# Group norms: the reciprocal deviation by a square root on ACT and a Newton step on DVE

## The edit

The variance of all 32 groups goes to ACT, which takes the square root in every partition (`gn_deviation`). DVE takes the reciprocal r of it, and makes one Newton step, r * (1.5 - 0.5 * v * r * r), whose last operation writes `gn_rstd` with each group's value doubled. The eight copies, POOL's power and the spreading matmul are gone. The centring of the first two tiles stands behind these operations in DVE's order. ACT loads the table of its square root by a dummy operation at the start of each layer, and in a triangle layer that of its sigmoid behind the square root.

```diff
-                base = 6 * l
+                base = 9 * l
...
-                for k in range(QUARTERS):
-                    last = dve.tensor_copy(gn_s[32 * k:32 * k + 32, 7, 0:GPQ], gn_s[32 * k:32 * k + 32, 5, GPQ * k:GPQ * (k + 1)])
-                last.then_inc(gn_var, 1)
                 mean = gn_s[:, 2, :].unsqueeze(2).to_broadcast([P, GROUPS, 2])
...
+                dve.wait_ge(gn_deviation, l + 1)
+                step(dve.reciprocal(gn_s[:, 7, :], gn_s[:, 6, :]), 7)
+                step(dve.tensor_tensor(gn_s[:, 0, :], gn_s[:, 7, :], gn_s[:, 7, :], ALU.mult), 8)
+                step(dve.scalar_tensor_tensor(out=gn_s[:, 1, :], in0=gn_s[:, 0, :], scalar=-0.5, in1=gn_s[:, 5, :],
+                                              op0=ALU.mult, op1=ALU.mult), 9)
+                dve.scalar_tensor_tensor(out=gn_rstd[:].rearrange("p (g e) -> p g e", e=2),
+                                         in0=gn_s[:, 1, :].unsqueeze(2).to_broadcast([P, GROUPS, 2]), scalar=1.5,
+                                         in1=gn_s[:, 7, :].unsqueeze(2).to_broadcast([P, GROUPS, 2]),
+                                         op0=ALU.add, op1=ALU.mult).then_inc(gn_ready, 1)
                 if l in TRIANGLES:
                     for t in range(FIRST):
                         centre(l, t, t % 2, t)
-                dve.wait_ge(gn_pow, l + 1)
-
-                for k in range(QUARTERS):
-                    last = dve.tensor_copy(gn_roots[32 * k:32 * k + 1, GPQ * k:GPQ * (k + 1)], gn_s[32 * k:32 * k + 1, 6, 0:GPQ])
-                last.then_inc(gn_picked, 1)
-                dve.wait_ge(gn_spread, l + 1)
-                dve.tensor_copy(gn_rstd[:].rearrange("p (g e) -> p g e", e=2),
-                                ps[:, 0, 0:GROUPS].unsqueeze(2).to_broadcast([P, GROUPS, 2])).then_inc(gn_ready, 1)
...
+            def load_table(function):
+
+                act.activation(table_probe[:, 1:2], table_probe[:, 0:1], function).then_inc(tables, 1)
+
+            def group_deviation(l):
+                act.wait_ge(gn_step, 9 * l + 5)
+                act.activation(gn_s[:, 6, :], gn_s[:, 5, :], ACT.Sqrt).then_inc(gn_deviation, 1)
+
+            act.wait_ge(s_const, 6)
             for l in range(layers):
+                load_table(ACT.Sqrt)
+                group_deviation(l)
                 if l in TRIANGLES:
+                    act.wait_ge(tables, l + TRIANGLES[l] + 1)
+                    load_table(ACT.Sigmoid)
...
             for l in range(layers):
-                pe.wait_ge(gn_picked, l + 1)
-                pe.matmul(ps[:, 0, 0:GROUPS], ones[:], gn_roots[:], start=True, stop=True).then_inc(gn_spread, 1)
```

More of the change, by code:

```diff
@@ L197, in build @@
         gn_s = sb("gn_s", [P, 8, GROUPS])
-        gn_roots = sb("gn_roots", [P, GROUPS])
+        table_probe = sb("table_probe", [P, 2])
         w1s = sb("w1s", [P, 3, 2 * HID], BF16)
@@ L239, in build @@
          sums_ready,
-                  gn_step, gn_var, gn_pow,
-         gn_picked, gn_spread, gn_ready,
+                  gn_step, gn_deviation, gn_ready, tables,
          anchor_ready,
@@ L253, in build @@
          in_moments, in_step, in_summed,
-         s_apart) = [sem(f"sem_{k}") for k in range(83)]
+         s_apart) = [sem(f"sem_{k}") for k in range(81)]
         x_loaded, gate_stored, xnew_stored, mres_loaded, qT_ready, hqT_ready = [
@@ L474, in _ @@
             pool.memset(root_power[:], 0.5).then_inc(s_const, 1)
-            pool.memset(gn_roots[:], 0.0).then_inc(s_const, 1)
+            pool.memset(table_probe[:], 1.0).then_inc(s_const, 1)
             pool.wait_ge(s_const, 5)
@@ L484, in shift @@
                     .then_inc(shift_ready, 1)
-            def group_rstd(l):
-                pool.wait_ge(gn_var, l + 1)
-                pool.tensor_tensor(gn_s[:, 6, 0:GPQ], gn_s[:, 7, 0:GPQ], half_power[:, 0:GPQ], ALU.pow).then_inc(gn_pow, 1)
             def centre(l, t, b, r):
@@ L554, in _ @@
                     mlp_weights()
-                group_rstd(l)
                 if l in TRIANGLES:
```

## What the kernel has to compute

```python
def _gn(v, G=32, eps=1e-05):
    B_, H_, W_, C_ = v.shape
    g = v.reshape(B_, H_, W_, G, C_ // G)
    m = jnp.mean(g, axis=(1, 2, 4), keepdims=True)
    s = jnp.var(g, axis=(1, 2, 4), keepdims=True)
    return ((g - m) / jnp.sqrt(s + eps)).reshape(v.shape)
...
x = x + _L0_conv_ref(_gn(x), ...)   # triangle: LN, gated projections, einsum bkjd,bkid->bijd, LN, out
x = x + _L1_conv_ref(_gn(x), ...)   # triangle, einsum bikc,bjkc->bijc
x = x + _L2_conv_ref(_gn(x), ...)   # MLP: LN, fp8-quantised linear, relu(a) * b, fp8-quantised linear
x = x + _L3_conv_ref(_gn(x), ...)   # triangle with mask
```

## Baseline

| | before |
|---|---|
| device time, median of 3 runs | 1729.5 us (1727.93 to 1732.51) |
| the profiled execution's own time | 1732.6 us |
| its span | 1730.8 us |
| busy PE / DVE / ACT / POOL | 1190.5 / 1359.7 / 1133.3 / 868.4 us |
| mean granted TensorE clock | 0.893 |
| chain that ended last | issue 27%, DVE 24%, POOL 21%, ACT 17%, PE 9% |
| group norms' moments ready at | 46.7, 428.7, 810.9 and 1344.3 us |
| ACT table loads | 2, of 1283 ns |

### Profiler output for the unedited kernel

One profiled execution on the slowest core, in us unless ns is written; L12 is line 12 of the kernel. 1 busy time (PEld: TensorE's weight loads), 2 busy tenths in 40 slices (PEclk: granted clock), 3 DMA queues, 4 the chain that ended last, 5 costly groups with the idle time before them and its releaser, 6 DMA issues.

```text
span 1730.8 us, 29949 instructions
## 1 busy us (share of the span) xinstructions
PE 1190.5 (69%) x9360; PEld 755.9 (44%) x9360; DVE 1359.7 (79%) x4087; ACT 1133.3 (65%) x2644; POOL 868.4 (50%) x591
## 2 busy tenths in 40 slices
PE   0588877545688887555998466667667577769665
PEld 0233366444333476444776133333333233338654
DVE  6888724998888725888999899999997777751688
ACT  0588824994688715993343677777774588851698
POOL 0799702552999503542555034444445777820454
PEclk9999998995899997885999589999988799999679
DMA  7245362875455363884443134444446334343477
GB/s 263 78 118 122 92 147 86 241 222 143 101 119 120 89 151 109 237 210 126 103 115 80 22 92 110 111 98 112 109 98 137 89 101 107 98 107 90 163 245 249
DMA packets 408782, 225.48 MB, mean 130 GB/s; under 512 B 343408, under 2 KB 343728, under 8 KB 408624
## 3 DMA queue, kind: packets, MB, share of 16 engines
q1 hardware_dynamic: 270192, 185.81, 39.2%
q10 hardware_dynamic: 138432, 37.76, 9.3%
HBM read 114.97 MB, written 66.06 MB: 105 GB/s over the span
## 4 chain that ended last, share of the span: by engine, by line
issue 27%; DVE 24%; POOL 21%; ACT 17%; PE 9%; DMA 2%; SPq 0%; POOLq 0%; DVEq 0%; ACTq 0%
ACT work L1091 12%; POOL ln_s L513 7%; DVE stats L801 5%; PE ps L1330 5%; POOL work L505 5%; POOL work L519 4%; POOL work L483 3%; ACT work L1073 3%; PE ps L1242 2%; DVE pairs L859 2%; POOL pairs L550 2%; ACT work L1104 2%; DVE stats L885 2%; DVE work L654 1%; DVE pairs L932 1%
## 5 line engine op out<-in xcount | busy, mean ns | idle before, releaser
L513 POOL TENSOR_TENSOR ln_s<-ln_s,half_power 128x8 f32<-128x8 f32 x216 | 363.2, 1682 | 439.6 <-DVE ln_s L810 306.2
L1255 PE MATMUL ps<-wfold,work 64*128 64x320 f32 x1728 | 341.2, 486 | 99.7 <-DVE pairs L859 52.2
L1091 ACT ACTIVATE work<-pairs,ln_s 128x64 f32<-128x64 f32 x720 | 290.8, 496 | 17.9 <-DVE ln_s L817 17.9
L1091 ACT ACTIVATE work<-work,ln_s 128x64 f32<-128x64 f32 x576 | 212.4, 430 | 126.3 <-DVE ln_s L817 126.3
L1255 PEld LDWEIGHTS ps<-wfold,work 64*128 64x128 f32 x1728 | 138.1, 189 | 271.3 <-DVE pairs L859 132.9
L1330 PE MATMUL ps<-work 128*128 128x128 f32 x864 | 160.8, 343 | 134.8 <-ACT work L1073 130.8
L859 DVE TENSOR_TENSOR pairs<-ps,work 128x256 f32<-128x256 f32 x288 | 169.0, 597 | 63.5 <-ACT work L1104 58.6
L1330 PEld LDWEIGHTS ps<-work 128*128 128x128 f32 x864 | 136.2, 240 | 167.3 <-ACT work L1073 167.3
L1104 ACT ACTIVATE work<-ps 128x384 f32<-128x384 f32 x432 | 194.4, 476 | 4.9 <-PE ps L1255 3.8
L1242 PE MATMUL ps<-ident,work 128*128 128x128 f32 x864 | 158.3, 313 | 45.1 <-ACT work L1091 28.8
L1073 ACT ACTIVATE work<-ps 128x512 f32<-128x512 f32 x216 | 128.7, 596 | 71.9 <-PE ps L1242 71.9
(11 more groups left out here) (156 smaller groups left out, 2366.9 us busy)
## 6 DMA issues: line engine op xcount, KB each, us to landing
work<-x_mid SPq DMA_DIRECT2D x144, 256.0 KB, 2.8
gate_dram<-work ACTq DMA_DIRECT2D x108, 256.0 KB, 2.8
work<-gate_dram SPq DMA_DIRECT2D x108, 256.0 KB, 3.3
work<-in_x_in SPq DMA_DIRECT2D x72, 256.0 KB, 2.8
work<-x_nat SPq DMA_DIRECT2D x144, 128.0 KB, 3.0
pairs<-in_x_in SPq DMA_DIRECT2D x4, 2304.0 KB, 19.0
work<-pairs SPq DMA_DIRECT2D x96, 96.0 KB, 3.0
work<-pairs ACTq DMA_DIRECT2D x96, 96.0 KB, 3.1
```

Of the source, the lines that this page charges most:

```text
L513: pool.tensor_tensor(ln_s[:, b, RSTD, :], ln_s[:, b, VAR, :], half_power[:, 0:U], ALU.pow)\
L1091: last = act.activation(dst[:, r % dst.shape[1], u * C:(u + 1) * C], src, ACT.Identity, scale=ln_s[:, b, RSTD, u:u + 1], bias=ln_s[:, b, S ...
L1255: last = pe.matmul(ps[:, PAIR_BANKS[n % 3] + odd, 0:PROJ], xnT[rows, b, pair * P:(pair + 1) * P], wfold[rows, q, 0:PROJ], start=True, stop ...
```

## Timing with the edit

The kernel needs nearly the same time, 0.41% less.

| | before | after |
|---|---|---|
| device time, median of 20 runs each | 1732.26 us (1718.75 to 1735.22) | 1723.95 us (1718.7 to 1728.59) |
| ratio | | 0.9959, 95% interval 0.9947 to 0.9972 |
| span of the profiled execution | 1730.8 us | 1721.7 us |
| variance ready to deviation ready, four norms | 4.14, 4.12, 4.22, 4.15 us | 1.43, 1.43, 1.44, 1.44 us |
| ACT table loads | 2 | 6 |

The ratio, taken from 1 and times 1732.26 us, is a gain of 7.1 us, with an interval of 4.9 to 9.2. The difference of the medians is 8.3 us. The 20 runs of before put it 2.8 us above the median of the three that the prediction started from.

The account below looks back on a forecast made before the run. The prediction held the kernel bound around each norm by the chain to the reciprocal deviation. Terms of 1.6 + 1.9 + 2.9 + 1.9 = 8.3 us led to 1721.5 us, 8 times in 10 between 1717.5 and 1726.5.

Parts of the forecast that it names:

- What bounds the time where the change acts: Around all four group norms: one chain of short dependent steps binds, nothing of the next layer starts before the reciprocal deviation.
- The new chain's length: Variance to deviation: an ACT square root and four small DVE operations with handovers, 1.3 to 1.4 us, about 2.9 us earlier.
- The sum: Gains behind the norms of layers 0 to 3: 1.6 + 1.9 + 2.9 + 1.9 = 8.3 us.
- the second layer's: Layer 1, triangle: POOL's scaling starts 2.2 us earlier, the third tile's load may take some back; gain 1.9 us.
- the fourth's: Layer 3, triangle: POOL's scaling, waiting for the first centring, starts 2.2 us earlier; gain counted as 1.9 us.
- some tenths: Behind triangle norms: the third tile's load starts a little later and may take back some tenths of a us.
- The table loads: Added loads on ACT around the norms: 1.28 us each, should be hidden in ACT's idle time.
- The load that stood in front of the first layer's first gates: A table load in the first gates of layer one goes away; nothing was counted for it.
- The strongest way to a slower time: MLP layer: 1.28 us table reloads in say 20 of 36 tiles, ending near 1747 us; slower by over 0.3%: 0.06.

## Afterwards

### Why the prediction was right

**What bounds the time where the change acts.** The prediction took the chain from variance to reciprocal deviation as the limit of every layer's start, with all of its shortening passed on to the end. That held, and it is the cause of the measured gain. The chain went from about 4.15 us to 1.44 us in each of four norms. With that latency put back by idle steps, the two centrings again ahead of it, and everything else of the change kept, the kernel took 1734.63 us, a ratio to before of 1.0006 (0.9990 to 1.0022), where the change alone has 0.9959. With the centrings ahead and no idle steps it took 1724.67 us, a ratio of 0.9949 (0.9930 to 0.9969), so it is the latency and not the order that counts. With 11.2 us of idle steps added to each norm, 44.9 us in all, it took 1767.72 us, 43.8 us more than the changed kernel. The work taken off POOL, DVE and PE gave nothing that can be measured: by the interval with the latency put back at most 1.7 us, and with the new work and the old latency the first work behind each norm came within 0.01 us of where it came before.

**The new chain's length.** From the variance, 1.3 to 1.4 us were forecast for square root, reciprocal and Newton step together, and 1.43 and 1.44 measured. The square root took 229 ns; the four DVE operations were each taken at the 0.22 us at which small ones follow one another, and the reciprocal took 353 ns. From this the deviation was forecast 2.9 us earlier, and it came 2.7 us earlier in the triangle layers (4.15 to 1.44) and 2.8 in the MLP layer: the 4.3 us taken as the old length reach to POOL's first scaling, 0.15 us past the deviation.

**The sum.** A gain of 1.6 + 1.9 + 2.9 + 1.9 = 8.3 us was forecast for the layers 0 to 3, the third of them the MLP; measured, from the variance to PE's first projection or ACT's first evacuation, 1.78 + 0.93 + 2.79 + 1.63 = 7.1 us. The ratio gives 7.1 us as well (4.9 to 9.2). The predicted 1721.5 us is 2.5 us under the measured 1723.95; the kernel before measured 1732.26 over 20 runs and not the 1729.5 from which the gain was taken off, and 8.0 us were taken off and not the 8.3 of the sum. That the medians differ by 8.3 us as well is luck: the terms come to 7.1.

**The term that was mis-sized** is the second layer's, half of what was forecast (0.93 us against 1.9), and a little the fourth's (1.63). POOL's first scaling started 2.15 us earlier in the second layer, close to the forecast 2.2, but POOL then lost part of it. The two first tiles' centring was moved behind the deviation. So the second centring now runs on DVE beside POOL's first scaling, and the pair of scalings takes 2.86 us instead of 2.48. And the third tile's load, which starts when the first tile is centred, arrives late in the second layer: it starts 0.36 us later from the variance (2.06 instead of 1.70) where POOL wants the tile 1.7 us earlier, and POOL stands 0.63 us for it. The last 0.15 us are a wait of POOL for DVE's first token statistics, behind the copies of the output weights. The prediction named that load as "some tenths" and took off 0.3; it did not see the slower scaling or the later statistics. With the centrings put back ahead of the deviation, the losses were gone: POOL's scalings took 2.48 us, no wait for the load was left, and the first projection of the second layer came 0.60 us earlier, though the deviation came 1.1 us later.

The Trainium skill, page "SBUF — State Buffer", section "SBUF: two separate sides", says that DVE and POOL share one pair of ports, and that whichever starts first holds it for its whole instruction, among others when DVE's operation has two inputs in SBUF and POOL's reads SBUF. The trace agrees that they hold each other up: POOL's scaling of 1.27 us (its median) took 1.64 us when the second centring, with two inputs in SBUF, had started before it, while that centring kept its 0.68 us. The two overlapped by 0.52 us and the scaling grew by 0.37, so the wait was shorter than the overlap. The copies of weights show it the other way round: each of 1.2 us ended 0.05 us after the scaling beside it, and with POOL empty each took 0.19 us.

**The table loads.** The four added ones cost nothing, as forecast: each is 1.28 us and falls into idle time of ACT, and none was waited for. With all of them in place and the old latency, the time was that of the kernel before. The load that stood in front of the first layer's first gates is gone from there, and the prediction counted nothing for it. Those gates came 3.2 us earlier from the variance, and PE's projections of the second tile 1.8 us earlier, as much as its first; from the third tile on there was more, and at the 36th the first layer had gained 2.1 us. With the old latency put back, 0.3 us were left at the 36th tile and none in the second layer, so this load is worth about 0.3 us; no run changed it alone. The strongest way to a slower time was a reload of 1.28 us in some 20 tiles of the MLP layer, for an end near 1747 us. It did not come: there are six loads in the whole kernel and none in that layer's tiles. The Trainium skill, page "ScalarE activation tables: per-element evaluation and per-set limits", section "What a function is on this engine", gives 1283 ns for a load, and the trace has 1283 ns for all six.

### What to carry to other kernels

Where every engine stands still for one small result, count the handovers and dependent instructions between its input and its first reader: each small operation on DVE or ACT cost 0.16 to 0.35 us here, and the power on POOL 1.7 us, while the gain is all passed on if nothing behind it has slack. Before work is moved behind such a chain because the chain is now short, look at what it released: the next tile's load, and an engine with which it now collides; here moving the centrings gave at most 0.2 us in a layer and took 0.6 in another. To know whether such a latency reaches the end, put idle steps into it: a large dose is read from the time, a small one only from the trace.

### What the runs showed of the hardware

- A DVE reciprocal of 128x32 took 343 to 354 ns, where other operations of that shape took 180 to 193.
- A copy of 64x64 on DVE took 0.19 us with POOL idle, and 1.21 to 1.25 us beside a scaling on POOL.
- The instruction behind a table load on ACT started 0.02 us after the load's end (load 1340.04 to 1341.32, next at 1341.34): 1.3 us in all.
- Unchanged stretches vary from execution to execution by nearly as much as the change is worth. From the first projection of layer 0 to the variance of layer 1 the six profiled executions took 365.8, 365.5, 366.9, 367.1, 361.2 and 366.9 us (before, after, with 52 idle steps, with the old latency put back, with the centrings ahead, with the weights' copies ahead), a range of 5.9 us in one stretch of four. The shortest of them belongs to the execution with the highest mean granted TensorE clock, 0.909 against 0.887 to 0.900, and its span was 1716.5 us. A single execution of each could not have shown a change of 8 us in the time, as the 20 of the kernel before spread from 1718.75 to 1735.22; the rows around the norms agree within 0.02 us where the code is the same.
